# Both LayerNorms on ScalarE, the gate product in one pass, and expert weights and set-up behind the first samples

## The chip, the core and the metric

The kernel runs on one core of one Trainium2 chip. The core has five engines that run at once, each through its own instructions in order, and meet only at semaphores: TensorE (PE), VectorE (DVE), ScalarE (ACT), GpSimd (POOL) and SyncE (SP, which here only issues transfers). The metric is the device time of one launch in microseconds (us), as the median of several runs.

## What is computed

Sixteen images are sampled, attended, joined with text tokens, mixed by a linear recurrence and passed through sixteen experts, of which each token uses two. Cut to its steps:

```python
q_feat = bilinear_sample(x, grid_32x32)                    # 1024 queries per image, C = 64
off    = gelu(layer_norm(q_feat @ W_o1 + b_o1)) @ W_o2     # 8 sampling points per query
samp   = bilinear_sample(x, grid + 4 * off)
k, v   = samp @ W_k.T, samp @ W_v.T
h      = softmax(q.k / sqrt(8)) . v                        # 8 heads
h      = concat([h, txt], axis=1)                          # 1152 tokens per image
xn     = (h - mean(h)) / sqrt(var(h) + 1e-5)               # first LayerNorm
s_t    = lambda * s_{t-1} + gamma * (B xn)_t + eps         # complex, over the batch axis
h      = h + real(C s) + d * xn
x2     = (h - mean(h)) / sqrt(var(h) + 1e-5)               # second LayerNorm
p      = top-2 of softmax(x2 @ gate_w + gate_b), renormalised
h      = h + sum_e p_e * (silu(x2 @ w1_e) * (x2 @ w2_e)) @ w3_e
```

## The kernel before

**Stages.** Per image `b` the kernel works in short pieces with two-letter names. A1 turns the map (16 pieces, L770 and L913) into a table of pixels, which SP writes to HBM (piece Q, `table_quarter`); A2, A3, B0 to B6 make the queries and the sampling indices; G (32 per image, L601) gathers two points for 128 queries each; D1 to D5 weight the gathered pixels (L1138), turn them (L748) and make keys, values and scores; S1 to S3 are the softmax. Then come three groups `g` of 384 tokens: P1 and P2 the first LayerNorm, P3 and P4 the recurrence, P5 and P6 the second LayerNorm, P7 the gate, P8 and P9 the two expert shares; X (16 per group, L658 and L659) is one expert's pair of products with `silu` (L842) and their product `hid` (L1038); W (L667) the output product; R and Z spread the shares and add up.

**What sets the order.** Each engine runs a string of letters, `ORDER`, written into the program by a planner: one letter is one piece (`KINDS`), and `pieces` counts off image and arguments. So pieces of up to three images are interleaved, and an engine never runs a later letter before an earlier one. X of a group is spread over the sampling of the next image.

**A LayerNorm before.** DVE sums the tokens' channels (L1011), scales to the negative mean (L1012) and subtracts it (L1017); ACT squares with an accumulated sum, one instruction for each of three token blocks (L848); POOL adds epsilon (L621) and takes the power -1/2 (L624); DVE multiplies, in P2 into `lnx` (L1023), in P6n into `x2n`, which holds each token's channels twice (L1026). There are 96 of them: 16 images, 3 groups, 2 each.

**The gate before.** `gate_r` holds the gate weights as a high and a low part of 16 columns each. P7 on PE multiplies each of three token blocks by one part and then by the other into the same 16 columns (L736), six products per group, 288 in all. Operands in `F32R` (`xsplit`, `w12`, `gate_r`) are such split parts.

**Set-up before.** SP issues the constants in four parts between the first loads of the map: among them `w3_sb` (part 1) and the raw `w1` and `w2` into the gather buffers `gath` (part 2, four transfers). DVE waits for all constants, splits `w1` and `w2` into parts (L960, L961) and computes the recurrence's phases; only then does it signal `setup_done` (L987), for which PE's `setup` (L637) waits ahead of the first A2, and POOL ahead of the first gather, since the raw weights lay in the gather buffers.

## Time and profile before

| | before |
|---|---|
| median of 3 runs | 2212.89 us (2212.0 to 2213.74) |
| profiled execution, its own time | 2211.29 us |
| its span | 2209.5 us |
| PE busy | 2039.3 us (92%) |
| DVE busy | 1774.3 us (80%) |
| POOL busy | 1521.6 us (69%) |
| ACT busy | 1185.6 us (54%) |

The span is the time from the first to the last instruction of the profiled execution. Busy time of PE is modelled, since products are pipelined: it holds short drains at which PE does nothing new. An engine's share over the whole span is a mean over three stretches with different limits: the start until the first experts, the long middle, and the last image.

### The profile page before, as it was taken

To read this page: it belongs to the slowest core of one execution; us is meant where nothing else is said; L and a number is where in the kernel's file an instruction comes from. 1 tells how busy PE (TensorE), PEld (TensorE's weight loads), DVE (VectorE), ACT (ScalarE), POOL (GpSimd) and SP (SyncE) were. 2 spreads that over 40 slices of the span, in tenths; PEclk is the share of its full clock that TensorE was granted. 3 is DMA by queue.
4 is the path that set the end of the run, shared out by engine and by line. 5 is a ranking of instruction groups with operands and counts; after the bars stand their busy time and mean duration, and the time that the engine had idled before them with its cause. 6 is when DMAs were issued, how large, how long until landed. Compare 5 with 4: busy or idle time off the path is not lost.

```text
span 2209.5 us, 42639 instructions
## 1 busy us (share of the span) xinstructions
PE 2039.3 (92%) x13857; PEld 1547.8 (70%) x13857; DVE 1774.3 (80%) x4292; ACT 1185.6 (54%) x3048; POOL 1521.6 (69%) x1753
## 2 busy tenths in 40 slices
PE   2468999999999999999999999999999999999998
PEld 1356666777777677777777777777777677776765
DVE  1346888888888888888988888898888889798875
ACT  1225555555565555656555565555556556654544
POOL 0378878768686877868686786868688686868700
PEclk9768999999999999999999999999999999999999
DMA  8786726666554666656465666646466664632200
GB/s 196 213 241 161 219 77 188 178 175 197 159 152 118 188 174 183 193 158 168 120 193 148 183 198 171 174 125 192 122 201 182 176 190 125 184 96 76 71 3 6
DMA packets 363274, 346.61 MB, mean 157 GB/s; under 512 B 49456, under 2 KB 313776, under 8 KB 362928
## 3 DMA queue, kind: packets, MB, share of 16 engines
q1 hardware_dynamic: 313904, 209.60, 34.8%
q0 software_dynamic: 49152, 134.28, 20.4%
q8 instruction: 114, 1.87, 0.3%
q14 instruction: 104, 0.85, 0.1%
HBM read 205.90 MB, written 137.89 MB: 156 GB/s over the span
## 4 chain that ended last, share of the span: by engine, by line
PE 65%; POOL 12%; DVE 11%; issue 8%; ACT 2%; DMA 1%; POOLq 0%; SPq 0%; DVEq 0%; ACTq 0%
PE bank_h L658 10%; PE bank_o L667 10%; POOL gath L601 9%; PE bank_d L748 9%; PE bank_h L659 9%; PE bank_d L758 9%; PE bank_z L677 4%; PE bank_p L694 4%; PE bank_a L770 2%; DVE hid L1038 2%; POOL rest L608 2%; DVE v_sb L1166 2%; DVE v_sb L1173 1%; PE bank_p L713 1%; PE bank_a L783 1%
## 5 line engine op out<-in xcount | busy, mean ns | idle before, releaser
L601 POOL DMA_INDIRECT gath<-table,idx x1024 | 1142.2, 1115 | 258.5 <-issue 239.6
L658 PE MATMUL bank_h<-xsplit,w 128*128 128x384 f32 x1536 | 588.4, 383 | 18.2 <-DVE hid L1038 16.9
L659 PE MATMUL bank_h<-xsplit,w 128*128 128x384 f32 x1536 | 522.0, 340 | 0.0
L842 ACT ACTIVATE silu<-bank_h 128x384 f32<-128x384 f32 x768 | 382.2, 498 | 241.2 <-PE bank_h L659 239.3
L1038 DVE TENSOR_TENSOR hid<-silu,bank_h 128x384 f32<-128x384 f32 x768 | 419.7, 550 | 81.4 <-ACT silu L842 73.5
L658 PEld LDWEIGHTS bank_h<-xsplit,w 128*128 128x128 f32 x1536 | 293.6, 191 | 118.3 <-issue 62.6
L1138 DVE TENSOR_TENSOR wsam<-gath,cw 128x1024 f32<-128x1024 f32 x256 | 312.9, 1222 | 50.7 <-PE bank_d L748 29.2
L667 PE MATMUL bank_o<-hid,w_sb 128*64 128x384 f32 x1536 | 336.6, 517 | 11.0 <-DVE scaled L1045 9.5
L748 PE MATMUL bank_d<-eye,wsam 128*128 128x128 f32 x2048 | 278.4, 280 | 22.6 <-DVE wsam L1138 21.3
L659 PEld LDWEIGHTS bank_h<-xsplit,w 128*128 128x128 f32 x1536 | 294.4, 192 | 3.1
L758 PE MATMUL bank_d<-w_kv,samT 128*128 128x256 f32 x1024 | 278.4, 395 | 5.5 <-ACT v_sb L898 2.7
L748 PEld LDWEIGHTS bank_d<-eye,wsam 128*128 128x128 f32 x2048 | 239.7, 144 | 61.6 <-DVE wsam L1138 38.1
L882 ACT COPY wide<-bank_p 128x384 f32<-128x384 f32 x384 | 185.4, 483 | 164.1 <-PE bank_p L694 163.5
L770 PE MATMUL bank_a<-eye,xin 128*128 128x128 f32 x1024 | 173.6, 296 | 77.7 <-DMA xin<-x_dram 44.2
L621 POOL TENSOR_SCALAR lns<-lns 128x3 f32<-128x3 f32 x96 | 39.7, 413 | 287.4 <-ACT lnsq L848 283.4
L913 ACT COPY pixmaj<-bank_a 128x512 f32<-128x512 f32 x256 | 150.4, 587 | 142.1 <-PE bank_a L770 139.9
L1045 DVE TENSOR_TENSOR scaled<-bank_o,wide 128x384 f32<-128x384 f32 x384 | 212.0, 552 | 13.6 <-PE bank_o L667 9.6
L758 PEld LDWEIGHTS bank_d<-w_kv,samT 128*128 128x128 f32 x1024 | 181.4, 194 | 52.3 <-issue 22.7
L608 POOL MEMSET rest<- 1x400 f32 x512 | 216.5, 423 | 0.2
L770 PEld LDWEIGHTS bank_a<-eye,xin 128*128 128x128 f32 x1024 | 128.4, 150 | 115.9 <-issue 56.1
L1144 DVE TENSOR_TENSOR k_sb<-k_sb,q_sb 128x256 f32<-128x256 f32 x256 | 108.0, 422 | 118.8 <-ACT v_sb L898 118.0
L894 ACT COPY k_sb<-bank_d 128x256 f32<-128x256 f32 x256 | 95.5, 373 | 155.7 <-PE bank_d L758 154.8
(157 smaller groups left out, 2705.0 us busy)
## 6 DMA issues: line engine op xcount, KB each, us to landing
table<-pixmaj SPq DMA_DIRECT2D x80, 1024.0 KB, 12.6
xin<-x_dram SPq DMA_DIRECT2D x256, 256.0 KB, 4.7
table<-pixmaj SPq DMA_DIRECT2D x32, 960.0 KB
table<-pixmaj SPq DMA_DIRECT2D x16, 1088.0 KB
gath<-table,idx POOLq DMA_INDIRECT x1024
out_dram<-ob SPq DMA_DIRECT2D x48, 96.0 KB, 7.1
gath<-w_dram SPq DMA_DIRECT2D x4, 512.0 KB, 9.0
interp_sb<-interp_dram SPq DMA_DIRECT2D x1, 1024.0 KB, 5.2
```

What stands on the lines that cost most here:

```text
L601: pool.indirect_dma_start(out=gath[buf][:, p, :, :].rearrange("p a c -> p (a c)"), out_offset=None, in_=table[par], in_offset=bass.Indirec ...
L608: nc.gpsimd.memset(rest[:], 0.0).then_inc(rested, 1)
L658: mm(bank[:, 0:GC], w12[:, e, which, 0, :], xsplit[gp][:], start=True, stop=False)
L659: mm(bank[:, 0:GC], w12[:, e, which, 1, :], xsplit[gp][:], start=False, stop=True).then_inc(ready, 1)
L667: last = mm(bank_o[C * h:C * (h + 1), 0:GC], w3_sb[:, 2 * q + h, :], hid[:, (2 * n + h) % HB, :], start=True, stop=True)
L748: last = mm(bank_d[:, 128 * (2 * f + pair):128 * (2 * f + pair + 1)], wsam[:, corner, 2 * pair:2 * pair + 2, :].rearrange("p n c -> p (n c)"),
L758: last = mm(bank_d[:, 256 * i:256 * (i + 1)], samT[:, 2 * f + i, :], w_kv[:], start=True, stop=True)
L770: last = mm(bank_a[:, 128 * r:128 * (r + 1)], xin[u % 2][:, HW * (4 * (c % 2) + r):HW * (4 * (c % 2) + r + 1)], eye[:], start=True, stop=T ...
L842: nc.scalar.activation(silu[e % 2][:], bank_h[r][:, 0:GC], ACT.Silu).then_inc(silu_done, 1)
L1038: tt(hid[:, n % HB, :], silu[e % 2][:], bank_h[r][:, 0:GC], ALU.mult).then_inc(hid_done, 1)
L1045: tt(scaled[n % SB][:], bank_o[:, 0:GC], wide[:, q, :], ALU.mult).then_inc(eo_scaled, 1)
L1138: tt(wsam[:].rearrange("p a n c -> p n a c"), gath[j % GB][:, 4 * f:4 * f + 4, :, :], spread(w, 3, C), ALU.mult).then_inc(weighted, 1)
```

## The change

- **LayerNorms.** DVE no longer takes part. P1 and P5 on ACT sum with an `Identity` whose scale is -1/64 (three instructions, results thrown into `x2n`), wait for these sums, then square with the negative mean as bias (three, accumulated). POOL adds epsilon, takes the power, and multiplies mean by power, a third instruction (`ln_pow`). Two new ACT pieces, P2n and P6n, normalise with scale and bias taken per token (three instructions each); P6n writes both copies of `x2n`. DVE's P1, P2, P5 and P6n are gone.
- **Gate.** P7 on PE makes both parts in one pass of 32 columns, three products per group in place of six; DVE adds the parts with one more instruction.
- **Set-up.** Raw `w1`, `w2` and `w3_sb` are issued behind the fourth table quarter of image 0, into `wide` and `hid` in place of the gather buffers; DVE splits them in three pieces ahead of D1 (1,1), (2,0) and (2,1) of image 0. The phases move to D1 (1,0), `rot` to D1 (3,0), ACT's parts to D2 of tiles 0 and 1, PE's to D2 (1,1). The first X waits for the split, the first W for `raw_in`; A2 waits for the constants alone, and POOL for no set-up.
- **Order.** All strings of `ORDER` are new; of POOL's the beginning is shown.

```diff
 ORDER = {
     "pool": (
-        "eooooooooooooooooooooeooooosoooowooooooooooosooowoooosooooooowooooosooeooowooooooosooooowoooooosoooo",
+        "eooooooooooooooooooooooosoeooxoooooooooooooosoooxoooosooooooooxooooosoeoooxooooooosoooooooxoooosoooo",
...
-            (gate_f[0:C, :], gate_w), (gate_f[C:128, :], gate_w), (w3_sb[:], w3.rearrange("e h o -> h e o")),
+            (gate_f[0:C, :], gate_w), (gate_f[C:128, :], gate_w),
...
                     if kind == "Q":
                         table_quarter(b, par, args[0])
+                        if b == 0 and args[0] == 3:
+                            for dst, src in raw_loads:
+                                sp.dma_start(dst, src).then_inc(raw_in, 16)
...
-                if k == 0 and b == 0:
-                    pool.wait_ge(setup_done, 1)
...
                         nc.gpsimd.tensor_tensor(lns[:, 2, :], lns[:, 1, :], neghalf[:, 0:GT],
-                                                ALU.pow).then_inc(ln_rstd, 1)
+                                                ALU.pow).then_inc(ln_pow, 1)
+                        pool.wait_ge(ln_pow, n)
+                        nc.gpsimd.tensor_tensor(lns[:, 3, :], lns[:, 0, :], lns[:, 2, :], ALU.mult).then_inc(ln_rstd, 1)
...
                         for k in range(GT):
-                            for part in range(2):
-                                last = mm(bank_p[:, NE * k:NE * (k + 1)], xsplit[gp][:, 128 * k:128 * (k + 1)],
-                                          gate_r[:, part, :], start=part == 0, stop=part == 1)
+                            last = mm(bank_p[:, 2 * NE * k:2 * NE * (k + 1)], xsplit[gp][:, 128 * k:128 * (k + 1)],
+                                      gate_r[:].rearrange("p a e -> p (a e)"), start=True, stop=True)
                         last.then_inc(logit_ready, 1)
                     elif kind == "D2":
                         j, f = args
+                        if b == 0 and (j, f) == (1, 1):
+                            setup()
...
                             if b == 0:
-                                setup()
+                                pe.wait_ge(const_in, N_CONST)
...
-                        act.wait_ge(ln_mid, n + 1)
+                        if nth == 0:
+                            if g == NGRP - 1:
+                                act.wait_ge(txt_in[par], 8 * (b - par) + 16)
+                            act.wait_ge(attn_done, 2 * b + (1 if g == 0 else 2))
+                        else:
+                            act.wait_ge(h2_done, NGRP * b + g + 1)
+                        wait(act, x2_ready, NGRP * b + g)
                         wait(act, ln_rstd, n)
+                        src = tokens(par, g, nth)
                         for k in range(GT):
-                            last = nc.scalar.activation(lnsq[:, k, :], lnx[:, k, :], ACT.Square,
+                            last = nc.scalar.activation(x2n[:, k, 0, :], src[:, k, :], ACT.Identity, scale=-1.0 / C,
                                                         accum_out=lns[:, 0, k:k + 1])
+                        last.then_inc(ln_mean, 1)
+                        act.wait_ge(ln_mean, n + 1)
+                        for k in range(GT):
+                            last = nc.scalar.activation(x2n[:, k, 1, :], src[:, k, :], ACT.Square, bias=lns[:, 0, k:k + 1],
+                                                        accum_out=lns[:, 1, k:k + 1])
                         last.then_inc(ln_sq, 1)
+                    elif kind in ("P2n", "P6n"):
+                        g, nth = args[0], 0 if kind == "P2n" else 1
+                        n = 2 * NGRP * b + 2 * g + nth
+                        act.wait_ge(ln_rstd, n + 1)
...
+                        for k in range(GT):
+                            dst, of = (x2n[:, k, :, :], spread(src[:, k, :], 1, 2)) if nth else (lnx[:, k, :], src[:, k, :])
+                            last = nc.scalar.activation(dst, of, ACT.Identity, scale=lns[:, 2, k:k + 1],
+                                                        bias=lns[:, 3, k:k + 1])
+                        last.then_inc(xn_ready, 1)
...
-            dve.wait_ge(raw_in, 64)
...
-            def layernorm(b, g, nth, src):
...
-            def normalise(b, g, nth):
...
+                        parts = bank_p[:, 0:2 * GT * NE].rearrange("p (k a e) -> p k a e", k=GT, a=2)
+                        link(top, tt(logit[:], parts[:, :, 0, :], spread(gateb[:], 1, GT), ALU.add))
+                        link(top, tt(logit[:], parts[:, :, 1, :], logit[:], ALU.add))
...
                     elif kind == "D1":
                         j, f = args
+                        if b == 0:
+                            if (j, f) == (1, 0):
+                                setup_phases()
+                            elif (j, f) == (3, 0):
+                                setup_rot()
+                            elif (j, f) in ((1, 1), (2, 0), (2, 1)):
+                                split_weights(2 * j + f - 3)
```

In the strings of POOL `o` is G and `e` is B1 in both; P1 is `s` in both, and P5 is `w` before and `x` after.

SP's issues of image 0 from the first table quarter to the map's fifth unit (`xin`), before (`gath<-w_dram` is the raw `w1` and `w2`; `w_sb`, further up and not in these rows, is `w3_sb`):

```order
L534 DMA table<-pixmaj 128x15x128 x2
L554 DMA d_row<-dvec_dram 128x64
L554 DMA gath<-w_dram 64x16x128 x4
L554 DMA w_off<-w_o_dram 16x16 x5
L519 DMA xin<-x_dram 64x1024 x2
```

The same stretch now:

```order
L534 DMA table<-pixmaj 128x15x128 x2
L555 DMA col<-gamma_dram 64x1 x2
L555 DMA d_row<-dvec_dram 128x64
L555 DMA w_off<-w_o_dram 16x16 x6
L519 DMA xin<-x_dram 64x1024 x2
```

The weights are gone from it. They stand now behind the last table quarter of image 0, ahead of the next loads of image 1's map, again on SP:

```order
L534 DMA table<-pixmaj 128x16x128
L570 DMA wide<-w_dram 64x16x128 x2
L570 DMA wide<-w_dram 64x8x128 x2
L570 DMA hid<-w_dram 64x8x128 x2
L570 DMA w_sb<-w_dram 128x16x64
L519 DMA xin<-x_dram 64x1024 x4
```

Five transfers of weights left the map's way, `w3_sb` among them, and seven smaller ones follow the whole table.

ACT in the middle of the program, a second LayerNorm between expert pieces (`state` ends P3, `h_1` are the tokens of group 1), before:

```order
L859 ACTIVATE state<-bank_p,col 128x384
L842 ACTIVATE silu<-bank_h 128x384 x2
L848 ACTIVATE lnsq,lns<-lnx 128x64 x3
L887 COPY samT<-bank_d 128x512
L842 ACTIVATE silu<-bank_h 128x384
```

And now:

```order
L901 ACTIVATE state<-bank_p,col 128x384
L858 ACTIVATE silu<-bank_h 128x384 x2
L872 ACTIVATE x2n,lns<-h_1 128x64 x3
L877 ACTIVATE x2n,lns<-h_1,lns 128x64 x3
L929 COPY samT<-bank_d 128x512
L858 ACTIVATE silu<-bank_h 128x384
L940 COPY k_sb<-bank_d 128x256
L944 COPY v_sb<-bank_d 128x256
L890 ACTIVATE x2n<-h_1,lns 128x128 x3
L858 ACTIVATE silu<-bank_h 128x384
```

Six small instructions stand in one block where three stood, and three more follow one `silu` and three copies later, ahead of the next `silu`.

## Rows read from the trace of the kernel before

**Rows 1.** The page: busy us, share of the span and instructions of each engine.

```profile
PE 2039.3 (92%) x13857; PEld 1547.8 (70%) x13857; DVE 1774.3 (80%) x4292; ACT 1185.6 (54%) x3048; POOL 1521.6 (69%) x1753
```

**Rows 2.** Busy us by engine in three stretches; then PE clock, DMA share, GB/s.

```profile
0.00:91.40 91.40, 27.50 (x221) 19.40 (x222) 20.27 (x59) 16.99 (x31) 2.67 (x11) 0.94 0.77 194
91.40:196.90 105.50, 69.72 (x415) 53.91 (x416) 43.66 (x81) 29.50 (x73) 82.52 (x96) 0.66 0.73 203
460.00:1930.00 1470.00, 1428.55 (x9914) 1096.88 (x9913) 1262.90 (x3060) 849.81 (x2192) 1102.70 (x1265) 0.99 0.60 170
```

**Rows 3.** Whom PE waited for in 460 to 1930: us, times, longest.

```profile
PE bank_a L770 <- ACT pixmaj L913: 12.3, 16, 0.8
PE bank_h L658 <- DVE hid L1038: 9.0, 23, 0.6
...
PE bank_o L667 <- DVE scaled L1045: 7.3, 10, 1.9
```

**Rows 4.** SP's issues in order of time: start us, us to issue, what, count.

```profile
11.56 0.59 SPq L554 DMA_DIRECT2D w_sb<-w_dram  x1
12.20 2.81 SPq L554 DMA_DIRECT2D b_st<-bmat_dram  x1
...
24.77 2.85 SPq L554 DMA_DIRECT2D d_row<-dvec_dram  x1
27.66 7.09 SPq L554 DMA_DIRECT2D gath<-w_dram  x4
34.79 4.17 SPq L554 DMA_DIRECT2D w_off<-w_o_dram  x5
39.01 1.13 SPq L519 DMA_DIRECT2D xin<-x_dram  x2
```

**Rows 5.** The timeline from the last map piece to the second image's loads.

```profile
67.31 0.59 ACT L913 COPY pixmaj<-bank_a 128x512 f32<-128x512 f32 x1 [1.27 <-PE bank_a L770]
...
68.45 4.45 SPq L534 DMA_DIRECT2D table<-pixmaj  x2
...
71.37 0.42 PE L640 MATMUL bank_p<-eye,b_st 128*64 128x128 f32 x1 [4.10 <-DVE hid L987]
...
91.39 1.24 POOL L601 DMA_INDIRECT gath<-table,idx  x1 [6.57 <-DVE idx L1218]
...
92.46 4.81 SPq L519 DMA_DIRECT2D xin<-x_dram  x4
```

**Rows 6.** POOL's timeline at the second image's B1.

```profile
158.03 1.68 POOL L616 TENSOR_TENSOR off_s<-off_s,neghalf 128x8 f32<-128x8 f32 x1 [8.52 <-DVE off_s L1189]
```

**Rows 7.** PE's timeline: the first gate; a gate in the middle and what follows it.

```profile
196.90 0.92 PE L736 MATMUL bank_p<-gate_r,xsplit 128*128 128x16 f32 x6
...
1057.35 0.73 PE L736 MATMUL bank_p<-gate_r,xsplit 128*128 128x16 f32 x6
1058.01 0.87 PE L667 MATMUL bank_o<-hid,w_sb 128*64 128x384 f32 x4
```

**Rows 8.** Groups by line: count | busy us, mean ns | idle before, releaser.

```profile
L736 PE MATMUL bank_p<-gate_r,xsplit 128*128 128x16 f32 x288 | 35.6, 244 | 0.7 <-DVE xsplit L1094 0.6
L882 ACT COPY wide<-bank_p 128x384 f32<-128x384 f32 x384 | 185.4, 483 | 164.1 <-PE bank_p L694 163.5
L859 ACT ACTIVATE state<-bank_p,col 128x384 f32<-128x384 f32 x48 | 27.9, 581 | 59.7 <-PE bank_p L713 59.7
L621 POOL TENSOR_SCALAR lns<-lns 128x3 f32<-128x3 f32 x96 | 39.7, 413 | 287.4 <-ACT lnsq L848 283.4
```

**Rows 9.** Tile `lns` alone over the span: DVE busy, POOL busy us, then clock.

```profile
0.00:2209.50 2209.50, 134.62 (x384) 135.56 (x192) 0.97 0.56 157
```

**Rows 10.** ACT's timeline, one LayerNorm's squares and the next instruction.

```profile
1023.22 0.26 ACT L848 ACTIVATE lnsq<-lnx 128x64 f32<-128x64 f32 x1
1023.38 0.20 ACT L848 ACTIVATION_READ_ACCUMULATOR lnsq<-lnx 128x1 f32 x1
...
1023.95 0.47 ACT L882 COPY wide<-bank_p 128x384 f32<-128x384 f32 x1
```

More of the change, by code:

```diff
@@ L128 @@
     ("P1", "act"): [(i,) for i in range(3)],
-    ("P1", "dve"): [(i,) for i in range(3)],
     ("P1", "pool"): [(i,) for i in range(3)],
@@ L132 @@
     ("P2", "act"): [(i,) for i in range(3)],
-    ("P2", "dve"): [(i,) for i in range(3)],
+    ("P2n", "act"): [(i,) for i in range(3)],
     ("P3", "pe"): [(i,) for i in range(3)],
@@ L139 @@
     ("P5", "act"): [(i,) for i in range(3)],
-    ("P5", "dve"): [(i,) for i in range(3)],
     ("P5", "pool"): [(i,) for i in range(3)],
@@ L144 @@
     ("P6", "dve"): [(i,) for i in range(3)],
-    ("P6n", "dve"): [(i,) for i in range(3)],
+    ("P6n", "act"): [(i,) for i in range(3)],
     ("P7", "pe"): [(i,) for i in range(3)],
@@ L381, in build @@
         lnsq = sb("lnsq", [128, GT, C])
-        lns = sb("lns", [128, 3, GT])
+        lns = sb("lns", [128, 4, GT])
         xnT = sb("xnT", [C, GC])
@@ L540, in out_group @@
                              ob[gp][:]).then_inc(out_done[gp], 16)
-            raw_loads = [(raw_w[n][C * half:C * (half + 1), :].rearrange("c (e h) -> c e h", e=NE),
-                          w.rearrange("e c h -> c e h")) for n, w in enumerate((w1, w2)) for half in range(2)]
+            raw_loads = [(raw[C * half:C * (half + 1), :].rearrange("c (e h) -> c e h", h=HID),
+                          (w1, w2)[which][first:last].rearrange("e c h -> c e h"))
+                         for which, first, last, raw in raw_w for half in range(2)]
+            raw_loads.append((w3_sb[:], w3.rearrange("e h o -> h e o")))
             loads = [(dst, src, const_in) for dst, src in const_loads]
-            loads += [(dst, src, raw_in) for dst, src in raw_loads]
             loads += [(dst, src, const_in) for dst, src in block_loads]
@@ L620, in run @@
                         pool.wait_ge(ln_sq, n)
-                        nc.gpsimd.tensor_scalar(lns[:, 1, :], lns[:, 0, :], 1.0 / C, EPS, ALU.mult,
+                        nc.gpsimd.tensor_scalar(lns[:, 1, :], lns[:, 1, :], 1.0 / C, EPS, ALU.mult,
                                                 ALU.add).then_inc(ln_var, 1)
@@ L887, in run @@
                         copy(samT[:].rearrange("p a b -> p (a b)"), bank_d[:]).then_inc(sam_stored, 1)
+                        if b == 0 and j == 0:
+                            setup()
+                        if b == 0 and j == 1:
+                            setup_state()
                     elif kind == "D3":
@@ L955, in _ @@
             step(nc.vector.memset(state[:], 0.0))
-            dve.wait_ge(raw_in, 64)
-            for n in range(2):
-                raw = raw_w[n].rearrange("p (e h) -> p e h", e=NE)
-                step(vcopy(w12[:, :, n, 0, :], raw))
-                step(tt(w12[:, :, n, 1, :], raw, w12[:, :, n, 0, :].bitcast(F32), ALU.subtract))
             step(vcopy(sel[:].rearrange("p (e c) -> p e c", c=C), spread(lnsq[:, 0, 0:NE], 2, C)))
@@ new lines, in setup_rot, with split_weights @@
+            def setup_rot():
+                dve.wait_ge(setup_a, 6)
+                step(ts(col[:, 14:16], col[:, 14:16], col[:, 7:8], None, ALU.mult))
+                step(ts(rot[:, 0:C], eye2[:], col[:, 14:15], None, ALU.mult))
+                step(ts(rot[:, C:128], eye2[:], col[:, 15:16], None, ALU.mult))
+                dve.wait_ge(setup_done, 1)
+                assert su.n == SETUP_V
+            def split_weights(n):
+                which, first, last, raw = raw_w[n]
+                raw = raw.rearrange("p (e h) -> p e h", h=HID)
+                high = w12[:, first:last, which, 0, :]
+                if n == 0:
+                    dve.wait_ge(raw_in, 16 * (2 * len(raw_w) + 1))
+                vcopy(high, raw).then_inc(split_v, 1)
+                dve.wait_ge(split_v, 2 * n + 1)
+                tt(w12[:, first:last, which, 1, :], raw, high.bitcast(F32), ALU.subtract).then_inc(split_v, 1)
@@ L998, in _ @@
+            off, soft, top = Chain(off_v, OFF_N), Chain(soft_v, 2 * SOFT_N), Chain(top_s, NGRP * TOP_N)
             skip, mix = Chain(skip_v, NGRP * 2), Chain(mix_v, 2)
@@ L1112, in run @@
                         g = args[0]
-                        top.start(b, TOP_N * g + 4)
+                        top.start(b, TOP_N * g + 5)
                         dve.wait_ge(gap_tanh, NGRP * b + g + 1)
```

274 lines of the change are left out of this document (123 added, 151 removed), and 4 rows, old and new, of the table KINDS.

## The prediction

> **What bounds the kernel now.** I read the page's shares first, then busy time by stretch, then PE's waits, and last the timeline of the start. PE is the busiest engine, with 92% of the span [rows 1]. By stretch that is more telling: up to the first gather at 91.4 us PE has 27.5 us of work, up to the first gate at 196.9 it has 69.7 of 105.5 us, at a mean clock of 0.66, and from 460 to 1930 it is busy 1428.6 of 1470 us, 97% [rows 2]. So in the middle an instruction taken from PE is worth nearly its time, and an instruction moved between other engines is worth only the wait of PE that it makes or ends; all of PE's idle time there is 41.5 us. Its largest named waits there are for ACT's map copies (12.3 us), for `hid` (9.0) and for `scaled` (7.3), the last two from DVE [rows 3]. In the start PE has too little to do, and there the total moves by as much as the first samples and the first experts come earlier.
>
> The sum is made against the profiled execution: 2211.3 us, of which 2209.5 is span. The median of the runs stands 1.6 us above it. Less than 0.2% of the time, 4.4 us, could not be told from no change here.
>
> **Weights off the map's way.** SP issues one transfer after the other. `w3_sb` takes it 0.59 us and the four raw weights 7.09 us, and the fifth unit of the map leaves only at 39.01 [rows 4]. That makes 7.7 us at least. Behind such large transfers an issue also takes longer than usual: `b_st` 2.81 and `d_row` 2.85 us against 0.59 for an ordinary one, and five `w_off` 4.17 against 5 x 0.59 [rows 4]. If all of this goes too, it is 2.2 + 2.3 + 1.2 = 5.7 more, 13.4 in all. Some of it belongs to the table quarter and not to the weights, so I take 10. Everything up to the end of the first table follows on SP in order and comes earlier by as much.
>
> The seven issues come back behind the last quarter. SP ended that at 68.45 + 4.45 = 72.9 and issued nothing until 92.46 [rows 5]; seven issues at up to 1.8 us each (7.09 / 4) are 12.4 us and fit. If that cover were gone, the second image's loads would start up to 12.4 us late, but these stand far ahead of their use.
>
> **Set-up behind the samples.** The last map copy ended at 67.31 + 0.59 = 67.90. PE then waited 4.10 us for `setup_done` and ran its set-up product until 71.79 [rows 5]; only then came A2. A2 now waits for the constants alone, which have long landed. I take 3.7 of the 3.9 us, the rest for the semaphore. From A2 to the first gather a chain through PE, ACT, DVE and POOL stays as it is. First gather: 91.4 - 10 - 3.7 = 77.7, with bounds 11 and 17 for the 13.7.
>
> The moved set-up costs DVE instructions between the first D1 pieces, and ACT two table loads. DVE was busy 43.7 of 105.5 us there and ACT 29.5 [rows 2], so I cost this at nothing. Without that cover it would be the moved DVE time, at most the 20.3 us that DVE had before the first gather [rows 2].
>
> **POOL at the second image.** After 20 of the 32 gather pieces POOL waited 8.52 us for DVE's statistics of the second image [rows 6], with gathers queued behind it. Its B1 now stands after 24 gathers and the first P1, and DVE's softmax of the first half stands ahead of DVE's B1. The whole wait can go, or come back as one for P1's squares. I take 5 of 0 to 8.5.
>
> **The gate.** Six products take PE 1057.35 to 1058.01, 0.66 us [rows 7]; the group is busy 35.6 us for 288 [rows 8]. Half the products, each of twice the columns but with the same 128 rows of weights, should take half the time if loading the weights sets the pace. Half of 48 x 0.66 is 15.8, half of 35.6 is 17.8; some of each gate is the drain that stays. I take 14, with 8 and 18 as bounds. DVE's extra addition lengthens the chain to the expert shares a little, under X pieces.
>
> **LayerNorms: what leaves DVE and what ACT gets.** All 384 DVE instructions on `lns` go: 134.6 us [rows 9]. With 48 additions for the gate back, DVE falls from 1774 to about 1650.
>
> ACT had three squares: from 1023.22 to the next instruction at 1023.95, 0.73 us [rows 10]. It gets three sums of the same form, 0.73. The squares take a bias per token: `state` with such a bias takes 581 ns against 483 for a copy of the same shape [rows 8], 0.10 more each, 0.3 in all. The normalising takes both scale and bias per token and no accumulator read: 0.16 (the distance from a square to its read) to 0.26 [rows 10], plus 0.20, times three is 1.1 to 1.4 us. Added: 0.73 + 0.3 + 1.1 = 2.1 per LayerNorm, 206 us for 96, bounds 2.0 to 2.5. ACT rises from 1186 to about 1390 us, some 64% of the new span.
>
> POOL adds one small product per LayerNorm, about 0.4 us by its neighbour; it waited 283 us in these very places for ACT's squares [rows 8], which hides 96 x 0.4 = 40 us of load. The chain itself grows by some 0.4 us.
>
> What of this ends on PE? To the good, `hid` and `scaled` waits of 16.3 us could go in the middle [rows 3]. To the bad, ACT runs in order, and each new block stands ahead of a `silu` that X of the next-but-one expert needs, or of key and value copies. X has three banks, and PE mostly has a D2, D3 or W between. I take zero, between 16 gained and 25 lost (0.26 us uncovered per LayerNorm).
>
> **Sum.** 13.7 + 5 + 14 + 0 = 32.7. 2211.3 - 32.7 = 2178.6, and as a median 2180.
>
> **Rivals.** *ACT becomes the wait.* The place is the first `silu` or copy behind P1, P5, P2n or P6n; ACT also stands still at P2n and P6n until POOL's third instruction, where DVE stood before. The price is up to 2.15 us for each of 96. At 0.34 us uncovered the gain of 32.7 is gone; from 0.39 the kernel is slower. With a quarter, 0.54 us, it is 52 us: 2232. Against it: in the middle PE waits for ACT only 12.3 us [rows 3], and ACT has a third of its time free even afterwards. For it: blocks are uneven, and PE has no slack. Chance 0.14, half of it slower.
>
> The Trainium skill, "ScalarE: Activation LUTs", section "Rules for kernel authors", speaks for this rival: adding and multiplying belong on VectorE, not on ScalarE. If every microsecond of that misplacement ended on PE, the time would be 2180 + 206 = 2386. The rows so far side with the change, since the engine relieved is the fuller one.
>
> *The start does not carry.* The transfers take longer than their issues, or the second image's table is late, so that gathers start earlier and experts do not. Then only set-up, gate and a little remain: 3.7 + 14 = 17.7, 2195. The low clock in this stretch [rows 2] shows how starved PE is, and whether an earlier start is used depends on the whole order. Chance 0.14.
>
> *DVE's relief counts.* At 86% in the middle (1262.9 of 1470 [rows 2]) DVE was the second bound; PE's 16.3 us of waits and part of its drains go: 2180 - 20 = 2160. Chance 0.14.
>
> **How the numbers follow.** The forecast has 0.58, with 2168 to 2195 as its own range. The range 2160 to 2205 leaves out half of the last rival and the part of the first that is near or above no change, about 0.18. Faster: 0.58 + 0.14 + 0.14 and 0.03 of ACT's rival make 0.89; same 0.04; slower 0.07.
>
> **What would show it.** The first gather at 75 to 81 us; no wait of POOL at the second image's B1 above 4 us; the first gate 17 us or more earlier; a gate's products in 0.3 to 0.4 us; DVE near 1650 and ACT near 1390; PE still at 97% from 460 to 1930, with no new wait for `silu` above 10 us. The forecast is wrong if PE's idle time in the middle grows beyond 65 us, or if its busy time falls by far more or less than the gate's 14 us, as drains do not show as waits.

## The result, and the profile of the changed kernel

The changed kernel takes 2262.03 us (2259.39 to 2269.3, 8 runs) against 2211.92 (2208.18 to 2213.74, 8 runs) of the kernel before: a ratio of 1.0231, interval 1.0219 to 1.0244. It is 50 us slower where 33 us faster was forecast, and above the range. The profiled execution took 2259.37 us, of which 2257.6 is span.

The page of the changed kernel, busy time of each engine:

```profile
PE 2032.5 (90%) x13713; PEld 1523.2 (67%) x13713; DVE 1682.4 (75%) x3958; ACT 1373.6 (61%) x3912; POOL 1520.0 (67%) x1849
```

Against [rows 1] PE has 7 us less to do, DVE 92 less, ACT 188 more, and POOL the same within 2. No engine but ACT has more work, and the span is 48 us longer: the loss is idle time. By stretch (busy us and count of PE, PEld, DVE, ACT, POOL; then clock, DMA share, GB/s), up to the first gather, up to the first `silu` and in the middle:

```profile
0.00:74.62 74.62, 25.68 (x220) 17.96 (x221) 10.03 (x38) 13.59 (x23) 2.66 (x10) 0.94 0.87 225
74.62:172.80 98.18, 60.08 (x390) 46.45 (x391) 51.63 (x100) 33.82 (x94) 83.00 (x94) 0.73 0.78 214
460.00:1930.00 1470.00, 1385.88 (x9557) 1047.36 (x9558) 1159.27 (x2721) 954.29 (x2728) 1062.11 (x1288) 1.00 0.58 164
```

The start is well ahead: the first gather at 74.6 us against 91.4 [rows 2], the first `silu` at 172.8 against 199.3 in the trace before, 26.5 us. All of it is lost again, and more. Measured from the first `silu` of an image to that of the next, the first two images take 153.3 and 134.6 us against 143.8 and 127.7, and each in the middle about 131.7 against 127.4. In 460 to 1930 PE is busy 94% and idle 84.1 us, against 41.5 [rows 2]. PE's busy time per image is nearly the same (1385.9 / 1470 x 131.7 = 124.2 us, before 123.8), so of the 4.3 us more per image 3.9 are idle time. Whom PE waits for there (us, times, longest):

```profile
PE bank_p L735 <- ACT x2n L890: 20.3, 16, 2.0
PE bank_o L675 <- DVE scaled L1078: 13.0, 10, 2.0
PE bank_p L702 <- ACT wide L924: 11.3, 21, 1.2
PE bank_a L779 <- ACT pixmaj L959: 10.0, 13, 0.8
PE bank_h L664 <- DVE hid L1071: 7.6, 21, 0.7
```

These `pixmaj` and `hid` rows are a little below [rows 3], and `scaled` is 5.7 us above. Grown most are two waits that end with ACT: for the second LayerNorm's result, and for `wide`, the experts' share spread by ACT's copies. Before they were small, and the first was for DVE:

```profile
PE bank_p L694 <- ACT wide L882: 1.0, 4, 0.3
PE bank_p L727 <- DVE x2n L1026: 0.8, 3, 0.5
```

Smaller rows further down have grown too: a second place that waits for `pixmaj` (6.1 us, none before), and `samT` and `v_sb` (4.9 together). What keeps ACT is seen on its own timeline, one second LayerNorm (start, duration, what; in brackets the idle time before):

```profile
1002.40 0.49 ACT L858 ACTIVATE silu<-bank_h 128x384 f32<-128x384 f32 x1 [0.44 <-PE bank_h L665]
1002.97 0.26 ACT L872 ACTIVATE x2n<-h 128x64 f32<-128x64 f32 x1
...
1003.84 0.35 ACT L877 ACTIVATE x2n<-h,lns 128x64 f32<-128x64 f32 x1
...
1004.85 0.47 ACT L858 ACTIVATE silu<-bank_h 128x384 f32<-128x384 f32 x1
1005.30 0.37 ACT L940 COPY k_sb<-bank_d 128x256 f32<-128x256 f32 x1
...
1006.74 1.26 ACT L890 ACTIVATE x2n<-h,lns 128x128 f32<-128x128 f32 x3 [0.79 <-POOL lns L629]
1007.91 0.47 ACT L858 ACTIVATE silu<-bank_h 128x384 f32<-128x384 f32 x1
```

From 1002.97 to 1004.85 nothing else runs on ACT. The `silu` behind the block starts as the block ends, with no wait of its own in its row; so does the next `silu` behind the normalising, which itself stood 0.79 us for POOL. Of the wait for `wide`, 12.3 us with a smaller row, 10.4 stand in 20 places where such passes run on ACT, without a gap, until the copy or until at most two instructions ahead of it. The larger wait, for `x2n`, is of another kind: there PE stands for the end of the LayerNorm's own chain, and not for a piece queued behind a block. One of the 16, with the first sum, the normalising and PE's next product:

```profile
563.91 0.26 ACT L872 ACTIVATE x2n<-h 128x64 f32<-128x64 f32 x1
...
567.40 1.26 ACT L890 ACTIVATE x2n<-h,lns 128x128 f32<-128x128 f32 x3 [1.15 <-POOL lns L629]
...
568.72 0.55 PE L735 MATMUL bank_p<-eye,x2n 128*128 128x128 f32 x3 [1.21 <-ACT x2n L890]
```

VectorE waits longer for ACT too. Its wait for `silu` in 460 to 1930, first before, then now:

```profile
DVE hid L1038 <- ACT silu L842: 38.8, 71, 1.0
```

```profile
DVE hid L1071 <- ACT silu L858: 93.1, 126, 2.1
```

That is 54 us more. Part of it only means that VectorE, with less of its own to do, comes to `hid` earlier: PE's wait for `hid` did not grow.

### The profile page after: what moved, and what is told of

Read it like the earlier page. It is cut to its first block, busy times and chain, and to the rows that moved or that the text cites. A ratio compares the mean times of both kernels' runs of the same rounds, so it can differ in the third digit from the quotient of the medians.

```text
span 2257.6 us, 42883 instructions
## 1 busy us (share of the span) xinstructions
PE 2032.5 (90%) x13713; PEld 1523.2 (67%) x13713; DVE 1682.4 (75%) x3958; ACT 1373.6 (61%) x3912; POOL 1520.0 (67%) x1849
## 4 chain that ended last, share of the span: by engine, by line
PE 49%; POOL 21%; issue 11%; DVE 10%; ACT 8%; DMA 0%; ACTq 0%; DVEq 0%; POOLq 0%
POOL gath L603 14%; PE bank_h L664 8%; PE bank_o L675 7%; PE bank_h L665 7%; PE bank_d L757 6%; PE bank_d L767 6%; PE bank_z L685 3%; PE bank_p L702 3%; POOL rest L610 3%; POOL lns L626 2%; ACT x2n L877 2%; ACT x2n L872 2%; PE bank_a L779 2%; DVE v_sb L1192 2%; PE bank_p L721 1%
## 5 line engine op out<-in xcount | busy, mean ns | idle before, releaser
L603 POOL DMA_INDIRECT gath<-table,idx x1024 | 1122.4, 1096 | 254.7 <-issue 247.1
L757 PEld LDWEIGHTS bank_d<-eye,wsam 128*128 128x128 f32 x2048 | 236.5, 143 | 74.6 <-DVE wsam L1164 47.1
L623 POOL TENSOR_SCALAR lns<-lns 128x3 f32<-128x3 f32 x96 | 26.2, 273 | 314.9 <-ACT x2n L877 311.9
L702 PE MATMUL bank_p<-dispT,sel 128*128 128x384 f32 x384 | 164.7, 429 | 14.9 <-ACT wide L924 14.7
## 6 DMA issues: line engine op xcount, KB each, us to landing
table<-pixmaj SPq DMA_DIRECT2D x80, 1024.0 KB, 11.6
```

The costliest lines, as they stand in the source:

```text
L603: pool.indirect_dma_start(out=gath[buf][:, p, :, :].rearrange("p a c -> p (a c)"), out_offset=None, in_=table[par], in_offset=bass.Indirec ...
L702: mm(bank_p[:, 0:GC], sel[:, 128 * q:128 * (q + 1)], dispT[:], start=True, stop=True).then_inc(wide_ready, 1)
L757: last = mm(bank_d[:, 128 * (2 * f + pair):128 * (2 * f + pair + 1)], wsam[:, corner, 2 * pair:2 * pair + 2, :].rearrange("p n c -> p (n c)"),
```

## The experiments

Every ratio is to the kernel before in the same session, whose median lay between 2209.2 and 2210.8 us.

**The three parts alone, in the old order.** e1_start moves the weights and the set-up, e2_gate makes the gate's pass, e3 does both, e4 moves the LayerNorms.

```diff
# e1: transfers, DVE's split, PE's and ACT's set-up moved as in the change
+                        if b == 0 and args[0] == 3:
+                            for dst, src in raw_loads:
+                                sp.dma_start(dst, src).then_inc(raw_in, 16)
# e2
-                            for part in range(2):
+                            last = mm(bank_p[:, 2 * NE * k:2 * NE * (k + 1)], ...
# e4: P1, P5 as in the change; P2n and P6n on ACT five and three pieces
# behind their sums (or ahead of P2, P6)
+    ("P2n", "act"): [(i,) for i in range(3)],
```

> The kernel before with only the weights and set-up moved behind the first table and samples; order, LayerNorms and gate as before. In the changed kernel the first gather came 17 us and the first silu 26 us earlier, but the first two images' periods grew by 9.5 and 6.9 us. Theory A (the LayerNorms on ScalarE made those periods longer, the start itself carries): 2185 to 2198 us. Theory C (an earlier start is given back while the first images run): 2205 us or more.

> The kernel before with only the gate's two parts in one pass. If half of each gate's 0.66 us is TensorE's path, 48 x 0.33 us = 16 us go: 2196 to 2202 us. If drains and the longer chain to the shares cover it: 2208 us or more.

> Both parts without the LayerNorms, in the order of before. Theory A (only the LayerNorms lose): the two gains add, 2172 to 2188 us, faster than both kernels. Theory C, or an interaction between the parts: 2200 us or more.

> The kernel before with only the LayerNorms moved to ScalarE, in the order of before; the normalising pieces stand about as many pieces behind the squares as in the changed kernel, and VectorE's LayerNorm pieces are deleted. Theory A (ScalarE's added 2.3 us per LayerNorm cost about 0.85 us each): 2212 + 84 = 2280 to 2305 us. Theory B (the new order is what costs, the LayerNorms are neutral): 2205 to 2225 us.

| | median us | ratio | interval |
|---|---|---|---|
| e1 start | 2201.28 | 0.9955 | 0.9939 to 0.9971 |
| e2 gate | 2213.6 | 1.002 | 1.0009 to 1.003 |
| e3 start and gate | 2204.87 | 0.9981 | 0.9969 to 0.9994 |
| e4 LayerNorms | 2277.47 | 1.0307 | 1.029 to 1.0324 |

So the LayerNorms alone cost 68 us, just under the 2280 to 2305 expected where they are what costs, and far from 2205 to 2225. The start gains 8 and not 18.7, between its two expectations. The gate gains nothing (2208 or more was expected for that), and start and gate together stay above the 2172 to 2188 of two gains that add. PE's largest wait of e4 in 460 to 1930:

```profile
PE bank_p L693 <- ACT wide L911: 27.6, 41, 1.4
```

PE's idle time there is 73.5 us, 32 more than before, and 26.6 of these are this wait. One of the 41, on PE and ACT:

```profile
518.37 0.27 ACT L859 ACTIVATE x2n<-h_sb 128x64 f32<-128x64 f32 x1
518.52 0.44 PE L693 MATMUL bank_p<-dispT,sel 128*128 128x384 f32 x1
...
520.15 0.19 ACT L864 ACTIVATION_READ_ACCUMULATOR x2n<-h_sb,lns 128x1 f32 x1
520.24 0.46 ACT L911 COPY wide<-bank_p 128x384 f32<-128x384 f32 x1
...
520.84 0.41 PE L693 MATMUL bank_p<-dispT,sel 128*128 128x384 f32 x1 [0.75 <-ACT wide L911]
```

PE's product for `wide` is done at 518.96. ACT copies it out only at 520.24, when the block of sums and squares is through, and PE's next product of this kind, into the same `bank_p`, waits for that copy. In the trace all 41 are like this: the late copy stands behind a LayerNorm block with no gap on ACT and at most one other instruction between. In the new order this wait is smaller (11.3), and PE waits for `x2n` instead. e2 shows where the gate's gain went. Its gate products, and PE's waits:

```profile
L735 PE MATMUL bank_p<-gate_r,xsplit 128*128 128x32 f32 x144 | 20.2, 241 | 0.4 <-DVE xsplit L1093 0.3
```

```profile
PE bank_h L658 <- DVE hid L1037: 16.0, 24, 1.1
...
PE bank_p L684 <- DVE dispr L1127: 9.3, 21, 0.8
```

The products fell from 35.6 to 20.2 us, and the wait for `hid` rose from 9.0 [rows 3] to 16.0, that for `dispr` from 8.1 to 9.3. In this stretch PE is busy 9.5 us less than before and idle 9.5 us more.

**The gate without its second addition.** e11 is e2 less this line, and so leaves out the low part of the gate's weights.

```diff
-                        link(top, tt(logit[:], parts[:, :, 1, :], logit[:], ALU.add))
```

> The kernel before with the gate's two parts in one pass, without VectorE's second addition (the low part of the gate's weights is left out of the logits). If the added VectorE link, 0.21 us in each of 48 gates and ahead of what waits for the gate, is what eats the 13.3 us that TensorE saves: 2196 to 2201 us, ratio 0.993 to 0.996. If the saving is lost for another reason (TensorE only waits longer at the next place): 2208 us or more, ratio 0.999 or more.

Measured 2205.14 us, ratio 0.9988 (0.9975 to 1.0000): between the two. The addition costs some 7 us (1.002 - 0.9988 of 2210) for 10 us of VectorE. Without it, some 3 us of the 15 that PE saves arrive (0.0012 x 2210), and the interval reaches down to none.

**Is it the order?** First the new order with the LayerNorms back on VectorE (e5), then with the old gate too (e8).

```diff
-    ("P2n", "act"): [(i,) for i in range(3)],
-    ("P6n", "act"): [(i,) for i in range(3)],
+    ("P1", "dve"): ..., ("P2", "dve"): ..., ("P5", "dve"): ..., ("P6n", "dve"): ...
```

> The changed kernel (its start, its gate, its order of work) with the LayerNorms given back to VectorE and GpSimd as before: mean by a reduction on VectorE, squares on ScalarE, two GpSimd steps, three steps of VectorE. Theory A, the LayerNorms' time on ScalarE is the loss and the new order of work is harmless: as the kernel with start and gate in the old order (ratio 0.998) or a little below, 2190 to 2208 us, ratio 0.990 to 0.999. Theory B, the new order of work costs: 2235 us or more, ratio 1.011 or more.

> As e5_order_without_ln, and the gate as before too (two products to a sum): what is left of the change is its start and its order of work. If one pass of the gate gains nothing in the middle of the kernel: equal to e5 or up to 6 us below it, 2186 to 2204 us, ratio 0.988 to 0.997, and so the fastest of all. If the gate's pass pays once the order fits it: 8 to 14 us above e5.

Both were slower than the changed kernel: 2290.45 (1.0369, 1.034 to 1.0397) and 2292.89 (1.0375, 1.0344 to 1.0406). By its number e5 falls under "the new order of work costs"; e8 missed both of its expectations. But the experiment does not test what it was meant to. In the new order ACT's squares stand where ACT itself makes the means, and now it found them missing (e5, 460 to 1930):

```profile
ACT lnsq L861 <- DVE lnx L1043: 62.7, 55, 2.4
```

In the kernel before it is 9.9 us in the same stretch. e5 thus measures, at least in part, a mismatch of order and owner, and not the order alone. The clean test is the change with the old order:

```diff
# e9: e3 and e4 together, ORDER as in e4
```

> All three parts of the change, start, gate pass and LayerNorms on ScalarE, in the order of work of the kernel before (the two normalising steps put five and three pieces behind their sums on ScalarE); only the new order of work of the changed kernel is missing. Theory A, the parts add up (start -8, gate pass 0 to +4, LayerNorms +68) and the new order wins back some 11 us of that: 2266 to 2282 us, ratio 1.025 to 1.032. Theory B, the new order costs: 2250 us or less, ratio 1.018 or less.

Measured 2277.25, ratio 1.0309 (1.0292 to 1.0326), against 1.0231 of the changed kernel. That is the first expectation. The new order wins back 17 us; it is not the cause.

**ScalarE's time by itself.** e6 adds six useless passes behind the squares of every LayerNorm of the kernel before and changes nothing else.

```diff
                         last.then_inc(ln_sq, 1)
+                        wait(act, idled, n)
+                        for k in range(GT):
+                            nc.scalar.activation(rest[64:128, C * k:C * (k + 1)], eye2[64:128, :], ACT.Identity,
+                                                 scale=-1.0 / C, accum_out=idle_s[64:128, k:k + 1])
+                        for k in range(GT):
+                            last = nc.scalar.activation(rest[64:128, C * (GT + k):C * (GT + k + 1)], eye2[64:128, :],
+                                                        ACT.Identity, scale=gateb[64:128, 0:1], bias=gateb[64:128, 1:2])
+                        last.then_inc(idled, 1)
```

> The kernel before, with six useless ScalarE passes of 64 columns behind the squares of every LayerNorm (three with an accumulated sum, three with scale and bias read through pointers), about 2.0 us, whose results nobody reads; LayerNorm itself stays as it was and the passes start when its squares are handed on. Theory A, what costs is that everything queued behind on ScalarE comes later: +45 to +65 us, ratio 1.020 to 1.030, without any change in the LayerNorm's chain. Theory C, what costs is that the LayerNorm's own chain became dependent on ScalarE, which stands at it until GpSimd has answered: +15 us at most, ratio up to 1.007. By the prediction's term (ScalarE has room): no change.

Measured 2338.9 us, ratio 1.0594 (1.0561 to 1.0627): 128 us slower, twice what was expected. One block on ACT, and PE's largest waits:

```profile
1008.69 0.19 ACT L850 ACTIVATION_READ_ACCUMULATOR lnsq<-lnx 128x1 f32 x1
1008.90 0.25 ACT L855 ACTIVATE rest<-eye 64x64 f32<-64x64 f32 x1
...
1009.62 1.07 ACT L858 ACTIVATE rest<-eye,gateb 64x64 f32<-64x64 f32 x3
1010.72 0.37 ACT L905 COPY k_sb<-bank_d 128x256 f32<-128x256 f32 x1
```

```profile
PE bank_p L696 <- ACT wide L893: 46.2, 31, 2.2
PE bank_d L760 <- ACT samT L898: 14.0, 10, 1.8
```

A block of 1.82 us (1008.90 to 1010.72), 96 times, is 175 us of ACT, and 128 / 175 = 73% of it ends on the span, without any result that someone waits for. In all 31 waits for `wide` the copy stands behind such a block, as in e4. ACT was busy only 58% of that kernel's span.

**The same passes, one by one.** e13 puts as many of them behind twelve of the sixteen `silu` of a group.

```diff
                         nc.scalar.activation(silu[e % 2][:], bank_h[r][:, 0:GC], ACT.Silu).then_inc(silu_done, 1)
+                        if e % 4 != 3:
+                            # one pass, by turns with a sum and with two pointers
```

> The same useless passes as in e6_scalar_load and as many of them (576: half with an accumulated sum, half through pointers; some 225 us of ScalarE in all), but no longer six in one block behind the squares of a LayerNorm: one at a time, behind twelve of the sixteen silus of each group. It tells apart why ScalarE's time costs 0.57 us per us. Theory D, the block: TensorE and VectorE wait because a piece of ScalarE that they need stands behind 2.3 us of passes; spread out, each piece is late by 0.5 us at most, and most of it lies in ScalarE's waits for TensorE: +50 us at most, ratio up to 1.023. Theory E, the total: ScalarE's pieces form a ring with TensorE's at every silu, and any added time counts wherever it stands: +100 us or more, ratio 1.045 or more.

Measured 2230.28 us, ratio 1.0086 (1.0067 to 1.0105): 20 us slower, not 128. ACT is busier than in e6; of PE's waits only that for `wide` has grown much, from 1.0 to 8.8:

```profile
PE 2047.8 (92%) x13857; PEld 1552.7 (70%) x13857; DVE 1779.1 (80%) x4292; ACT 1417.2 (63%) x3912; POOL 1504.1 (67%) x1753
```

```profile
PE bank_a L772 <- ACT pixmaj L925: 13.4, 18, 0.9
...
PE bank_p L696 <- ACT wide L894: 8.8, 21, 1.0
```

Work that nobody waits for costs a tenth of itself in single passes behind `silu` (20 us for 232 of ACT), and most of itself in a block of 1.8 us behind a LayerNorm's squares. e13 changed the length and the place at once; a block behind a `silu`, or single passes behind the squares, was not tried.

**Less of the block in the changed kernel.** e7 leaves the three mean passes out, and so the mean.

```diff
-                        for k in range(GT):
-                            last = nc.scalar.activation(x2n[:, k, 0, :], src[:, k, :], ACT.Identity, scale=-1.0 / C,
-                                                        accum_out=lns[:, 0, k:k + 1])
-                        last.then_inc(ln_mean, 1)
```

> The changed kernel without its three mean passes on ScalarE: the means stand at zero, so this part of LayerNorm is left out. It takes some 1.1 us of ScalarE from each of 96 LayerNorms, of the 2.3 us that the change added. Theory A (ScalarE's time in front of what is queued): 25 to 45 us below the changed kernel's 2262, 2217 to 2237 us, ratio 1.002 to 1.011. Theory C (only ScalarE's standing at GpSimd's answer counts, and that stays as it is): within 10 us of 2262, ratio 1.018 or more.

Measured 2225.01 us, ratio 1.0072 (1.0045 to 1.01): 37 us below the changed kernel for 73 us of ACT (1373.6 to 1300.2), half a microsecond per microsecond, as expected where ACT's time in front of others counts. But the passes are also a part of the LayerNorm's chain, and e7 shortens both: in 460 to 1930 PE is idle 22 us less, and 12 of these are the wait for `x2n` (20.3 to 8.3), only 3 that for `wide` (11.3 to 8.1).

**ScalarE's standing for GpSimd.** In the changed kernel ACT stands 64.7 us at the normalising steps over the span; e12 moves these steps back.

```diff
# ORDER["act"]: P2n at least six pieces behind P1, P6n four behind P5
```

> The changed kernel with the normalising steps moved back in ScalarE's order, to six pieces behind the first sums and four behind the second (they stood two to six behind), so that GpSimd's answer is there when ScalarE comes to them. Nothing else changes. If ScalarE's 64.7 us of standing at these steps count: 20 us or more below the changed kernel, 2242 us or less, ratio 1.014 or less. If the time of the passes themselves is what counts, standing or not: within 10 us of 2262, ratio 1.018 to 1.027.

The standing halved:

```profile
ACT x2n L890 <- POOL lns L629: 23.8, 24, 1.8
ACT lnx L890 <- POOL lns L629: 8.3, 13, 1.5
```

The time did not fall: 2265.66 us, ratio 1.0263 (1.0246 to 1.028). In e4, in the old order, ACT stood only 15.6 us for GpSimd over the span, and e4 loses more. The standing by itself does not make the loss.

**What VectorE's relief is worth.** e10 takes the mean's two VectorE instructions from the kernel before, and leaves the mean out.

```diff
-                link(ln, red(lns[:, 0, :], src, AX_X, ALU.add))
-                link(ln, ts(lns[:, 0, :], lns[:, 0, :], -1.0 / C, None, ALU.mult))
```

> The kernel before without the two VectorE instructions that make the mean of each LayerNorm (a constant is added instead of minus the mean, so the mean is left out): 96 times 0.35 + 0.24 us, some 56 us of VectorE. ScalarE, GpSimd and the order stay. It prices what a microsecond of VectorE is worth. Prediction's term (VectorE's 135 us are worth nothing): 2211 us, within 4. Theory A2, both engines lie on the way of TensorE (six useless ScalarE passes cost 128 us, the move of the LayerNorms 68, so that VectorE's relief gave back some 45 to 60 of 135): 15 to 30 us faster, ratio 0.986 to 0.993.

Measured 2199.85 us, ratio 0.9956 (0.9943 to 0.9968): 10 us faster for 56 us of VectorE's instructions, 0.18 per microsecond, between the two expectations. VectorE's wait for `silu` in 460 to 1930 rose from 38.8 to 53.8 us, though ACT does what it did: less work on VectorE alone lengthens that wait.

**Taking the changed kernel's blocks apart.** If a block costs and single passes do not, the first LayerNorm, whose result PE reads only some 7 to 9 us after it is made (in the changed kernel, around 1000), could be given one pass at a time. e14 does that; e15 only moves VectorE's first reader of the result (P3) back; e16 does both.

```diff
# e14, first LayerNorm of a group: sums, squares and normalising are held,
# and one of them is run behind each further piece of ACT
+                        held.extend([(f, k) for f in (mean, square) for k in range(GT)])
# e15: ORDER["dve"]: P3 five pieces ahead of P4
```

> The changed kernel, all its work kept, with the nine ScalarE passes of the first LayerNorm of each group no longer in blocks: one pass behind each of the next pieces of ScalarE (the first normalising step stands at least seven pieces behind the sums; in the last image everything stands as it did). The second LayerNorm, whose result is wanted five to eight pieces later, keeps its blocks. Theory D, the block in front of what is queued costs: of the LayerNorms' 68 us the first one's half falls to some 10, 15 to 30 us below the changed kernel's 2262, 2232 to 2247 us, ratio 1.010 to 1.017. If the changed kernel's loss hangs on something else than blocks: within 8 us of 2262, ratio 1.019 or more.

> The changed kernel with one thing moved: VectorE's two additions for the skip around the scan (the first reads the first LayerNorm's result) stand five pieces ahead of the piece that needs them, not two or three pieces behind the LayerNorm; in the last image nothing moves. It is the control of e16. VectorE stood there for 11.6 us in 460 to 1930: 0 to 12 us below the changed kernel, 2250 to 2262 us, ratio 1.018 to 1.024.

> e14_after_spread with the same move: in e14 VectorE stood 105.7 us at this addition, for a result that the taken-apart passes gave later. Theory D (blocks in front of what is queued cost) once the reader of the later result is moved too: 15 to 30 us below its control, 2225 to 2245 us, ratio 1.007 to 1.016. If blocks are not what the changed kernel loses by, or lateness of the result costs as much at the next reader: at or above the control, 2255 us or more.

| | median us | ratio | interval |
|---|---|---|---|
| e14 | 2389.0 | 1.0817 | 1.0795 to 1.0838 |
| e15 | 2255.12 | 1.0203 | 1.0185 to 1.0222 |
| e16 | 2339.41 | 1.0574 | 1.0542 to 1.0606 |

e15, the control, came as expected, some 6 us below the changed kernel (0.0028 x 2210). e14 is slower than either of its expectations. e16 lies above its control, as was expected if blocks are not what the changed kernel loses by, or if a late result costs as much at the next reader. In e14 the result is late, and VectorE stands for it, 105.7 us against 11.6 in the changed kernel. In e16 that is gone, GpSimd still waits long (278.9 us in e14), and PE's wait for the second LayerNorm has doubled (460 to 1930 each):

```profile
DVE lnsq L1121 <- ACT lnx L909: 105.7, 32, 4.8
```

```profile
POOL lns L623 <- ACT x2n L890: 263.4, 46, 14.3
```

```profile
PE bank_p L735 <- ACT x2n L909: 39.4, 21, 3.4
```

GpSimd's step stands in order ahead of the next gathers, so a later sum holds these up: its wait there was 185.0 us in the changed kernel. A LayerNorm differs from e13's useless passes in that three engines stand in order for each of its steps. In the old order, then, the loss on PE is what stands queued behind the block (e4). In the changed kernel it is that and the wait for the LayerNorm's own result, and how much of the 50 us each makes stays open: e7 shortens both, and e14 and e16 make the result later while they take the block apart. That the changed kernel can be mended by pacing alone is not shown; both attempts to spread the passes failed.

**The best version** that leaves nothing out is e1_start, 2201.28 us: below the kernel before and 61 us below the changed one.

## Why the prediction was wrong, point by point

**The step that failed** is the LayerNorm term, "I take zero, between 16 gained and 25 lost". The move costs 68 us by itself (e4). The load was sized nearly right: ACT's busy time grew by 188 us where 206 was worked out, 2.0 per LayerNorm for 2.1. The step from load to wait was wrong: the cover named for it, "X has three banks, and PE mostly has a D2, D3 or W between", holds for `silu`, but the share products go one after the other through the one `bank_p`, and each waits for ACT's copy of the one before into `wide`. That copy stood behind the blocks: 27.6 us of PE's waits in 460 to 1930 of e4, 1.0 before. That ACT "has a third of its time free", held against the rival, did not help either: e6's ACT was busy 58% and the time grew by 128 us. The rival *ACT becomes the wait* was the mechanism in e4, with a chance of 0.14. Its place was right there (the first `silu` or copy behind the block), and 68 us over 96 LayerNorms are 0.71 us each, a third of the 2.1; its example was a quarter. In the changed kernel a second place came up: PE's largest wait is for the second LayerNorm's result itself (20.3 us of the 84.1 idle), which the prediction did not price as a wait of PE. What the rival named besides, ACT's standing at P2n and P6n, does not make the loss by itself (e4, e12).

The two sides of the 68 us can be set apart only roughly: at e7's 0.50 per microsecond, ACT's 196 us in e4 (1381.1 against 1185.6) are 98, and at e10's 0.18 VectorE's 135 us of instructions give back 24, an estimate of 74 against the 68 measured. With e6's rate the first number would be higher; that these rates add is not shown. So *DVE's relief counts* was real, at about a fifth of a microsecond for each.

**The gate** was taken at 14 and brought nothing (e2: 4.4 us lost, 2 at least). The busy time did what was said: 35.6 [rows 8] to 20.4 us, since a product of 32 columns takes 243 ns where one of 16 took 244. What failed is the sentence it rested on, that an instruction taken from PE in the middle is worth nearly its time: PE's waits for `hid`, `dispr` and `scaled` took its place (e2). The prediction's list of PE's largest waits had left out `dispr`, 8.1 us and third. And DVE's added link, costed at a little under X pieces, costs 7 us (e11).

**The start** was taken at 13.7 and 5. The first gather came 15.3 us earlier in e1 and 16.8 in the changed kernel, within the 11 to 17 given. SP's fifth map load left at 28.09 against 39.01 [rows 4], 10.9 us where 10 was taken:

```profile
25.31 2.74 SPq L555 DMA_DIRECT2D w_off<-w_o_dram  x6
28.09 1.11 SPq L519 DMA_DIRECT2D xin<-x_dram  x2
```

The weights' own issues and `b_st`, 0.59 us now, account for most of it; the slow issue behind the table quarter stayed and fell on other constants (two of `gamma` 4.60 us, 1.24 before). What failed is that it carries whole to the end, as the rival *The start does not carry* had it. In e1 the first `silu` came 10.8 us earlier and the span ended 10.2 us earlier, 8 by the medians. The moved set-up, costed at nothing, stands in that stretch; that it takes the 4.5 us is likely but was not tried apart. And the 5 us of GpSimd's wait hang on the order. In e1 it is still there, in the changed kernel it is gone at the second image:

```profile
146.24 1.68 POOL L621 TENSOR_TENSOR off_s<-off_s,neghalf 128x8 f32<-128x8 f32 x1 [9.62 <-DVE off_s L1223]
```

```profile
154.97 1.68 POOL L618 TENSOR_TENSOR off_s<-off_s,neghalf 128x8 f32<-128x8 f32 x1
```

It comes back with the later images: in 460 to 1930 GpSimd stands 36.2 us at this place, where it stood 3.2. The granted clock is also no gauge of how starved PE is, as the prediction read it: in the kernel before it was 1.00 (the 2.4 GHz level) in the first 60 us, with PE busy 13.2 us, and 0.53 (near the 1.2 GHz level) from 91.4 to 130, with PE busy 25.7 of 38.6.

**The marks that were set.** The first gather (74.6, just ahead of 75 to 81), GpSimd's wait (none), the first gate (171.1 against 196.9 [rows 7]) and a gate's products came about as written, DVE and ACT nearly (1682 and 1374 for 1650 and 1390). DVE's busy time fell 32 us less than its instructions, mostly because their records overlap: added up one by one they fell by 118 us, where 125 was worked out, but time that two records share counts once as busy. Both marks against the forecast came: PE's idle time in the middle, 65 us as the bound, read 84.1, and PE's busy time over the span fell by 7 us, half of the gate's 14. VectorE's wait for `silu` grew by 54 us where 10 was the bound. Marks of the start said nothing on the total.

**The Trainium skill's rules.** The Trainium skill, "ScalarE: Activation LUTs", section "Rules for kernel authors", has adding and multiplying on VectorE. The runs agree with its direction: moved to ScalarE, they cost. The price is a third of the 206 us of misplaced work and not all of it, 2277 in e4 and not 2386; the trace of before, by shares alone, had sided with the change. The Trainium skill, "Perfetto Trace Analysis", section "Optimizing Scalar/DVE Operations", says that with a saturated VectorE some work may go to ScalarE, and that instructions may be broken up where an engine that is not saturated makes others wait. Here VectorE was busy 86% of the middle, and the first cost 3% (e4); the second held for work nobody waits for (e13 against e6, the place changed with it), and failed for the LayerNorm itself (e14, e16).

## What to carry to other kernels

On an engine that runs in order, ask how long a block stands ahead of the next piece that a busier engine needs, and whether that piece has a second buffer; price the block by that. Here a free third of the engine's time hid single passes between its waits, and not a block of 2 us. Ask too who waits for the block's own result. Moving work from a fuller engine to an emptier one can lose if it does not lie in the emptier one's gaps; and to cut a chain apart so that it does, look at every engine that stands in order for its result. Where an engine at 97% still waits for several others, work taken from it can come back as waits for them, as the gate's did, so test such a term alone before adding it to a sum.

## What the runs showed of the hardware that was not expected

GpSimd's first LayerNorm step, three columns wide, takes 413 ns in the mean before [rows 8] and 273 now, though the instruction is the same. Its own view shows why a mean misleads (duration ns least/median/longest), before and now:

```profile
L621 POOL TENSOR_SCALAR lns<-lns x96: 192/198/2312, 176.9 to 2168.6; 128x3 f32<-128x3 f32 x96
```

```profile
L623 POOL TENSOR_SCALAR lns<-lns x96: 197/198/1174, 149.7 to 2213.3; 128x3 f32<-128x3 f32 x96
```

Mostly it takes 0.2 us, and sometimes ten times that. What holds it up then was not tried.

A small ScalarE pass is mostly not its data (groups by line: busy us, mean ns; the last has 128 columns, the others 64):

```profile
L872 ACT ACTIVATE x2n<-h 128x64 f32<-128x64 f32 x144 | 35.1, 245 | 6.4 <-DVE h L1105 5.7
L877 ACT ACTIVATE x2n<-h,lns 128x64 f32<-128x64 f32 x144 | 48.6, 338 | 1.5
L890 ACT ACTIVATE lnx<-h_sb,lns 128x64 f32<-128x64 f32 x144 | 53.0, 436 | 19.8 <-POOL lns L629 19.8
L890 ACT ACTIVATE x2n<-h,lns 128x128 f32<-128x128 f32 x144 | 60.6, 485 | 44.9 <-POOL lns L629 44.9
```

One value read per token adds 93 ns (338 - 245), a second 98, and 64 further columns only 49. The Trainium skill, "ScalarE: Activation LUTs", section "What ACT_TABLE_LOAD costs", gives 93 ns for each such operand, and the trace agrees.
